# Second phase: the up filter along w as two groups of four banks, the down filter along w one slot later

**Profiler page.** The page is one execution under the profiler, slowest core; times in us unless marked ns, Lnnn a source line. Parts: engine busy times, 40 slices in busy tenths (PEclk is TensorE's granted clock), DMA queues, the critical chain, the costliest instruction groups (busy, mean ns, idle before and its releaser), DMA issues.

```text
span 2629.8 us, 48799 instructions
## 1 busy us (share of the span) xinstructions
PE 2467.9 (94%) x14260; PEld 1159.7 (44%) x14260; DVE 1824.5 (69%) x2067; ACT 1677.2 (64%) x3216; POOL 642.2 (24%) x741
## 2 busy tenths in 40 slices
PE   4999999999999999999999998899999999999997
PEld 2333333333333333333333333366555565565653
DVE  3887887888888888888888886345565555555562
ACT  1677777777777777777777776545544555445551
POOL 3322312312313313313213210022222222222220
PEclk8899999999999999999999998899999999999998
DMA  2132232232232232232232231104333343334324
GB/s 52 30 70 56 49 73 55 51 73 54 51 74 53 49 77 54 48 78 54 47 77 55 47 66 27 30 25 112 80 88 104 104 103 80 96 96 112 96 73 112
DMA packets 170802, 179.62 MB, mean 68 GB/s; under 512 B 36616, under 2 KB 137992, under 8 KB 170760
## 3 DMA queue, kind: packets, MB, share of 16 engines
q1 hardware_dynamic: 170184, 177.91, 29.5%
q10 hardware_dynamic: 576, 1.18, 0.3%
HBM read 67.81 MB, written 50.89 MB: 45 GB/s over the span
## 4 chain that ended last, share of the span: by engine, by line
PE 83%; ACT 8%; issue 3%; DVE 2%; SPq 1%; DMA 1%; POOL 1%; ACTq 0%; DVEq 0%; POOLq 0%
PE banks L1384 23%; PE banks L1396 19%; PE banks L1535 9%; PE banks L1522 6%; ACT probs L913 6%; PE banks L1546 4%; PE banks L1311 3%; PE banks L1490 2%; PE banks L1477 2%; PE banks L1274 2%; PE banks L1373 2%; PE banks L1321 1%; PE banks L1485 1%; PE banks L1456 1%; PE banks L1314 1%
## 5 line engine op out<-in xcount | busy, mean ns | idle before, releaser
L1113 DVE TENSOR_REDUCE neg_max<-banks 128x1 f32<-128x1024 f32 x1024 | 1233.4, 1221 | 286.4 <-PE banks L1373 285.0
L913 ACT ACTIVATE probs<-banks 128x512 f32<-128x512 f32 x2048 | 1094.4, 601 | 355.5 <-PE banks L1384 352.3
L1384 PE MATMUL banks<-qs,ks 50*128 50x512 f32 x2048 | 800.4, 457 | 73.9 <-ACT probs L913 65.0
L1373 PE MATMUL banks<-ks,qs 48*128 48x512 f32 x2048 | 798.8, 464 | 12.8 <-DMA ks<-parts 9.1
L1384 PEld LDWEIGHTS banks<-qs,ks 50*128 50x128 f32 x2048 | 330.6, 185 | 709.2 <-ACT probs L913 407.1
L1396 PE MATMUL banks<-probs,v_ones 128*32 128x512 f32 x4096 | 550.5, 610 | 0.0
L1373 PEld LDWEIGHTS banks<-ks,qs 48*128 48x128 f32 x2048 | 333.2, 188 | 40.3 <-DVE neg_max L1113 26.6
L1535 PE MATMUL banks<-probs,v_new 128*128 128x512 f32 x512 | 261.9, 609 | 0.0
L1522 PE MATMUL banks<-ks,qs 128*128 128x512 f32 x768 | 247.1, 433 | 1.3 <-ACT rest L984 1.2
L1200 DVE TENSOR_REDUCE neg_max<-banks 128x1 f32<-128x1024 f32 x128 | 156.6, 1224 | 128.6 <-PE banks L1522 128.3
L655 POOL TENSOR_SCALAR v_ones<-v_new 128x256 f32<-128x256 f32 x64 | 25.3, 405 | 592.7 <-PE banks L1396 537.9
(11 more groups left out here) (183 smaller groups left out, 2657.3 us busy)
## 6 DMA issues: line engine op xcount, KB each, us to landing
qs<-parts SPq DMA_DIRECT2D x384, 64.0 KB, 2.3
ks<-parts SPq DMA_DIRECT2D x366, 64.0 KB, 2.3
up_dram<-centered SPq DMA_DIRECT2D x64, 256.0 KB, 3.2
z_h<-up_dram SPq DMA_DIRECT2D x64, 256.0 KB, 4.3
down_dram<-parts SPq DMA_DIRECT2D x128, 128.0 KB, 2.2
v_ones<-down_dram SPq DMA_DIRECT2D x32, 512.0 KB, 4.8
x_in<-in_x SPq DMA_DIRECT2D x16, 512.0 KB, 3.3
heads_out<-pv SPq DMA_DIRECT2D x256, 32.0 KB
```

What stands on the lines that cost most here:

```text
L913: nc.scalar.activation(probs[:, g % RING, q, :], banks[:, ring_bank(i, j), :], ACT.Exp, scale=SCALE0).then_inc(s_exp, 1)
L1113: nc.vector.tensor_reduce(neg_max[:, p % 2, j, c:c + 1], banks[:, 2 * j:2 * j + 2, :].rearrange("n a m -> n (a m)"), AX_X, ALU.max, negate ...
L1373: ins = nc.tensor.matmul(banks[:, 2 * (t % 2) + k, :], qs[r:r + KROWS, p, c * P:(c + 1) * P], ks[r:r + KROWS, p, k * HALF:(k + 1) * HALF], ...
L1384: nc.tensor.matmul(bank, ks[r:r + KROWS + 2, p, c * P:(c + 1) * P], qs[r:r + KROWS + 2, p, k * HALF:(k + 1) * HALF], start=True, stop=True ...
```

**Starting point.**

| What | Value |
|---|---|
| Time, median of 3 runs | 2633.17 us (2630.69 to 2636.94) |
| Time of the profiled execution, and its span | 2631.55 us, 2629.8 us |
| TensorE matmuls busy | 2467.9 us (94%) |
| VectorE, ScalarE busy | 1824.5 us (69%), 1677.2 us (64%) |
| Share of TensorE in the chain that ended last | 83% |
| One image, 2001 to 2054 us: TensorE's slot 13 (no job in it), slot 14 (`up_w0`, `up_w1`) | 1.14 us (2006.10 to 2007.24), 2.45 us (2007.24 to 2009.69) |
| The same image: slot 18 (`up_w4` to `up_w7`), slot 19 (no job in it) | 2.51 us (2014.88 to 2017.39), 1.40 us (2017.39 to 2018.79) |

**Reference program.**

```python
x = _L2_conv_ref(x, ...)   # group norm, qkv, softmax over 1024 x 1024, projection, residual
x = _L3_conv_ref(x, bias, up_filter, down_filter)

def _L3_conv_ref(input, bias, up_filter, down_filter):
    ...
    out = _sep_upfirdn(out, upf, UP, 1, UP_PAD)              # 12 taps along w and along h, size doubled
    out = jax.nn.leaky_relu(out, NEG_SLOPE) * FLRELU_SCALE
    out = _sep_upfirdn(out, down_filter, 1, DOWN, DOWN_PAD)  # 12 taps along w and along h, size halved
    ...
```

**Change tried.** The four jobs `up_w0` to `up_w3`, until now two pairs in banks 6 and 7, become one group in banks 2, 3, 6 and 7, as `up_w4` to `up_w7` are already. The groups move to slots 17 and 19, the pairs of the down filter along w to slots 21 and 23, `down_h0` to slot 31, `var0` to slot 16, and the three parts of the activation on VectorE to slots 19, 20 and 22.

```diff
-GROUPS = [("up_h0", "up_h1"), ("up_h2", "up_h3"), ("up_w0", "up_w1"), ("up_w2", "up_w3"), ("up_w4", "up_w5", "up_w6", "up_w7"),
+GROUPS = [("up_h0", "up_h1"), ("up_h2", "up_h3"), ("up_w0", "up_w1", "up_w2", "up_w3"), ("up_w4", "up_w5", "up_w6", "up_w7"),
           ("down_w0", "down_w1"), ("down_w2", "down_w3")]
 JOBS_B = [
...
-    (12, "mean0", "next", 6), (14, "up_w0", "last", 6), (14, "up_w1", "last", 7), (16, "up_w2", "last", 6), (16, "up_w3", "last", 7), (17, "var0", "next", 6),
-    (18, "up_w4", "last", 2), (18, "up_w5", "last", 3), (18, "up_w6", "last", 6), (18, "up_w7", "last", 7),
-    (20, "down_w0", "last", 2), (20, "down_w1", "last", 3), (22, "down_w2", "last", 6), (22, "down_w3", "last", 7),
+    (12, "mean0", "next", 6), (16, "var0", "next", 6),
+    (17, "up_w0", "last", 2), (17, "up_w1", "last", 3), (17, "up_w2", "last", 6), (17, "up_w3", "last", 7),
+    (19, "up_w4", "last", 2), (19, "up_w5", "last", 3), (19, "up_w6", "last", 6), (19, "up_w7", "last", 7),
+    (21, "down_w0", "last", 2), (21, "down_w1", "last", 3), (23, "down_w2", "last", 6), (23, "down_w3", "last", 7),
     (23, "qk0", "next", 4), (24, "qk1", "next", 5), (25, "qk2", "next", 4), (26, "qk3", "next", 5),
-    (30, "down_h0", "last", 6), (32, "down_h1", "last", 7)]
+    (31, "down_h0", "last", 6), (32, "down_h1", "last", 7)]
...
                     for name in (jobs_b_at(i, m - 1) if m else []):
                         move_b(i, name)
-                    for k, (slot, blocks, e) in enumerate(((16, slice(0, 2), 0), (18, slice(2, 4), 0), (20, slice(0, 4), 1))):
+                    for k, (slot, blocks, e) in enumerate(((19, slice(0, 2), 0), (20, slice(2, 4), 0), (22, slice(0, 4), 1))):
                         if m == slot and last:
                             moved_b(dve, i, *[f"up_w{4 * e + a}" for a in range(4)[blocks]])
```

**After the run.** Run time went up by 0.92%.

| Kernel | Time, median | Profiled span | TensorE busy |
|---|---|---|---|
| before | 2633.17 us (2630.69 to 2636.94) | 2629.8 us | 2467.9 us (94%) |
| after | 2655.99 us (2655.07 to 2662.60) | 2652.9 us | 2459.3 us (93%) |

The changed kernel is slower: ratio 1.0092, 95% interval 1.0061 to 1.0124. TensorE's busy time fell by 8.6 us and the span grew by 23.1 us, so TensorE is left without work for longer.

The account below looks back on a forecast made before the run. It took TensorE as the limit in the second phase: about 1.3 us per element removed, but the down filter's wait for VectorE made the net +0.3 us; fifteen elements, about 5 us, gave 2638 us (2624 to 2646).

Parts of the forecast that it names:

- The order on VectorE: VectorE's slot 22: copies of the first down pair come before the last activation, which the second down pair waits for.
- The chain of 4.6 us from the first down pair to the second: Down filter: 1.13 us until copies start, 1.2 copies, 2.2 activation, 0.1 signal; 4.6 us against 3.38 before.
- From first down pair to q product: TensorE, down filter to first product for q: 5.36 us before, about 5.65 us after.
- The first down pair itself starts about when it did: TensorE ahead of the down filter: the lost pair is offset by one more slot ahead, so the start hardly moves.
- Removing a pair from slot 14: TensorE, slot 14: 2.45 us with its pair against 1.14 us for slot 13 without; about 1.3 us per element removed.
- a wait for the last softmax exponential: First fused group, banks 2 and 3: waits for the exponential, expected about when needed; 0 to 0.3 us more.
- idle time counted only by its own length: TensorE before the second down pair: about 2.95 us of other work, so some 1.65 us idle.
- The sum: Whole kernel: net +0.3 us per element, times fifteen elements about 5 us slower.
- the drain hardly changes: End of the kernel, after the last element: hardly any change in time.
- The strongest way to the other side: VectorE does the activation before the copies: no wait, full 1.3 us per element kept, 2614 us; chance of faster 0.15.

**Why the prediction was wrong.**

It forecast 2638 us (2624 to 2646), slower by some 5 us; measured were 2655.99 us, slower by 22.8 us. The main cause of the loss is that VectorE's last activation stands behind copies that wait for TensorE, so that TensorE idles 1.85 us per image for it. The forecast named it; three terms of its sum were wrong or missing.

- **The order on VectorE, right, and the main cause.** TensorE runs down along w as two pairs of jobs. The forecast said that in VectorE's program the copies of the first pair would come ahead of the last activation, which the second pair needs. TensorE waits there for 1.85 us in each of 15 images (27.8 us in all). Turning round that order alone took the kernel from 2655.99 to 2621.24 us, below the kernel before (2631.30 us beside it); moving only the activation behind those copies in the kernel before took that from 2631.30 to 2661.56 us, and its images from 54.2 to 55.87 us.
- **The chain of 4.6 us from the first down pair to the second, too short.** It took 4.86 us: copies start after 1.23 us (1.13 forecast), the activation 1.20 us later, it lasts 2.28 us (2.2, though the rows of the kernel before had 2.29), and 0.15 us pass until TensorE starts (0.1). From the start of the second pair to the first product for q then are 1.14 us (1.02 us with the order turned round). From first down pair to q product that is 6.00 us, against 5.36 before and 5.65 forecast: 0.64 us lost per image instead of 0.29.
- **"The first down pair itself starts about when it did", wrong by 0.38 us.** From the start of slot 14 to it are 13.32 us (2070.61 to 2083.93), 12.94 before (2007.24 to 2020.18). Removing a pair from slot 14 gave 1.31 us, as forecast, but the ordinary slot that now stands ahead of the down pair costs 1.40 us, and slot 17 with its fused group lasts 2.71 us (2074.60 to 2077.31), against 2.51 us for slot 18 with the like group before; that makes 0.29 of the 0.38 us. In the trace the fused group starts at 2076.26 us, 0.25 us after VectorE has moved the group norm's variance (`var0`) out of bank 6, which the group needs; that this move holds it up was read from the rows, not tried. The forecast had allowed 0 to 0.3 us for a wait for the last softmax exponential here, but left it out of its sum. By the rows that exponential comes in by way of VectorE: the move stands behind a reciprocal that had waited 0.39 us for it.
- **The step that failed most: idle time counted only by its own length.** In five of the 15 images the granted clock of TensorE fell behind the wait (0.54 over 3.4 us in one of them). Four of these images took 57.03 us instead of 55.34, 6.8 us in all; in the last, the slowed work fell into a wait for a DMA that the kernel before has there too. With two useless matmuls put into the wait, the kernel took 2650.73 us and every image 55.33 to 55.40 us, without a fall of the clock behind the wait; this rests on one profiled execution of each kernel. The Trainium skill, "TensorE: Matmul & The Clock Gate", section "What's actually happening", states that the clock follows how busy the engine has lately been and knows two levels, 1.2 and 2.4 GHz; the rows agree, as the fall came with the idle time and went when that was filled.
- **The sum.** Per image 0.38 + 0.64 + 0.10 elsewhere = 1.12 us, where 0.3 had been forecast. Over the fourteen steps from the first of the 15 images to the last that is 15.7 us, and with 6.8 us for the clock 22.4 us, of the 23.1 us between the profiled spans of before and after. That the drain hardly changes held: from the first down pair of the last image to the end it is 69.8 us, 69.6 before, although the second down pair in the drain now waits 3.65 us for VectorE, 1.49 us before.
- **The strongest way to the other side, right in kind.** Were the activation done before the copies, the forecast had said, 2614 us would come out. That order gave 2621.24 us: images of 53.30 us, 0.92 us less than before rather than 1.3, as the 0.38 us above stay.

**What to carry to other kernels.**

When work moves to other slots, follow each engine's own program order past the slots and ask what now stands ahead of the instruction that another engine waits for; work that is ready can sit behind work that is not. Add up such a chain with start delays as the rows have them, as a gain of 1.3 us per image against a wait of about the same size leaves a difference that a few tenths turn round. And an idle gap on TensorE can cost more than itself: look at the granted clock of the stretch behind it.

**What the runs showed of the hardware.**

That the clock fell after an idle gap of only 1.85 us was not expected, nor that it did so in some images alone: in 5 of 15 images of the changed kernel, four of them with the same work around the gap as the images in which it stayed up. In the kernel before with the late activation, gaps of 1.42 us left the clock up in all images of the profiled execution. And a float32 matmul call of 128x512 shows as two instructions of some 0.43 us each (eight for four calls, 3.5 us). The last image and the drain took 69.8 us in the changed kernel and 74.7 us in the one with two matmuls in the wait, at mean granted clocks of 0.84 and 0.77: this end alone makes whole times of such kernels differ by some microseconds.
